# A GNN and mixture-of-experts kernel: weight products at the very start, experts begun beside the last scatters, and unused matmuls ahead of both

## What was changed

- W1 is loaded in four pieces right behind the first x; its products run for two experts at step -2, three at step -1 and three at step 0, where it was four each at steps -1 and 0. The constants and factors that they need are made first.
- 32 unused 128-column matmuls stand on either side of the transposes of the small rows, and 100 more ahead of the first tile's transposes.
- The conversion of adj moves ahead of the second normalization in ScalarE's step.
- The high and low halves of W1 are made at steps 3 to 7, those of W2 behind the last routing; the last b2 rows are split early and pass through DRAM.
- The low lists are taken in two parts: first the full tiles that the first six steps (`FIRST`) fill, then the rest. The table of tiles is made from three groups instead of two, before the last positions are known. The first eight pairs are loaded once six steps of scatters have landed; the padding of the lists' tails and the wait for the last two steps come behind those loads.
- The last batch's power runs on GpSimd behind one more step of scatters, and the positions of the batch before are made ahead of the last statistics.

```diff
...
+FIRST = STEPS - PAIR
+assert FIRST * G * P - (E - 1) * (P - 1) >= RING * P
 LAG = 2
+WARM = (32, 32, 100)
...
+        RING_AT = STEPS - SLOTS_SR
+        assert RING_AT * G + RING <= FIRST * G
+        R = SR[:].rearrange("p r g c -> p (r g) c")[:, RING_AT * G:RING_AT * G + RING]
...
+        FIRST_EXPERTS = (range(0, 2), range(2, 5), range(5, 8))
...
-            for n in range(2):
-                load_x(n)
-                load_adj(n)
+            load_x(0)
+            for k in range(HE):
+                sp.dma_start(w1f[:, 2 * k:2 * k + 2], W1[2 * k:2 * k + 2].rearrange("e d h -> d e h"))\
+                    .then_inc(w1_in[k], 16)
+            load_adj(0)
+            load_x(1)
+            load_adj(1)
             for n in range(2, SLOTS_X):
                 load_x(n)
-            sp.dma_start(w1f[:], W1.rearrange("e d h -> d e h")).then_inc(w1_in, 16)
-            for e in range(2):
-                sp.dma_start(w2f[:, e * 4:(e + 1) * 4], W2[e * 4:(e + 1) * 4].rearrange("e (c p) d -> p e c d", p=P))\
-                    .then_inc(w2_in, 16)
+            for k in range(2):
+                sp.dma_start(w2f[:, k * HE:(k + 1) * HE],
+                             W2[k * HE:(k + 1) * HE].rearrange("e (c p) d -> p e c d", p=P)).then_inc(w2_in[k], 16)
...
+            sp.wait_ge(b2_ready, 2)
+            for k in range(2):
+                sp.dma_start(b2parts[k], b2half[:, k]).then_inc(b2_out, 16)
+            sp.wait_ge(b2_out, 32)
+            sp.dma_start(b2t[0:2], b2parts[:, :, :]).then_inc(b2_in, 16)
             sp.wait_ge(consts, N_CONSTS)
             sp.dma_start(rows[PAD_SEG:PAD_SEG + P, :], padrow[:, :]).then_inc(padded[0], 16)
-            sp.wait_ge(fill_ready, 1)
-            pad_tails(sp, 0, E - 1, padded[0])
-            for n in range(STEPS - SLOTS_SR, STEPS):
+            for n in range(FIRST):
                 landed(sp, n)
-            sp.wait_ge(padded[0], 16 * E)
             sp.wait_ge(tab_ready, 7)
...
             for i in range(TURNS):
                 load(*at(i))
+            sp.wait_ge(fill_ready, 1)
+            pad_tails(sp, 0, E - 1, padded[0])
+            pad_tails(sp, E + 1, LISTS, padded[1])
+            for n in range(FIRST, STEPS):
+                landed(sp, n)
+            sp.wait_ge(padded[0], 16 * E)
...
+                pool.wait_ge(xlow_ready, n + 1)
...
-                if b is not None:
-                    pool.wait_ge(gap_ready, b + 1)
-                    pool.tensor_tensor(rt[:, 7], euler[:], rt[:, 6], ALU.pow).then_inc(ex_ready, 1)
+                if b is not None and b < BATCHES - 1:
+                    power(b)
+                if j == STEPS + 1:
+                    power(BATCHES - 1)
...
+            def keep_w1(experts_of):
+                for e in experts_of:
+                    act.wait_ge(w1_product, e + 1)
+                    nc.scalar.activation(w1f[:, e], bank[(RK, LG)[e % 2]], ACT.Copy).then_inc(w1_kept, 1)
+            def adjacency(n):
+                act.wait_ge(adj_in[n % 2], 16 * (n // 2 + 1))
+                if n >= 2:
+                    act.wait_ge(msg_done, 3 * (n - 1))
+                nc.scalar.activation(AF[:, n % 2], ADJ[:, n % 2], ACT.Copy).then_inc(adj_f32, 1)
...
+                if group(m) and group(j + 2):
+                    adjacency(j + 2)
...
+                if j == -2:
+                    adjacency(0)
+                    keep_w1(FIRST_EXPERTS[0])
                 if j < 0 and has_roots(j):
                     roots(j)
                 if -1 <= j <= 0:
-                    for e in range((j + 1) * 4, (j + 2) * 4):
-                        act.wait_ge(w1_product, e + 1)
-                        nc.scalar.activation(w1f[:, e], bank[(RK, LG)[e % 2]], ACT.Copy).then_inc(w1_kept, 1)
-                if 5 <= j < 5 + C:
-                    c = j - 5
+                    keep_w1(FIRST_EXPERTS[j + 2])
+                if 3 <= j < 3 + C:
+                    c = j - 3
                     act.wait_ge(scales_ready, 1)
                     nc.scalar.activation(w1h[c][:], w1f[:, :, c * P:(c + 1) * P], ACT.Copy, scale=sc[:, 3:4])\
                         .then_inc(high_ready, 1)
-                    nc.scalar.activation(w2h[c][:], w2f[:, :, c], ACT.Copy, scale=sc[:, 4:5])\
-                        .then_inc(high_ready, 1)
+                if STEPS - 1 <= j <= STEPS:
+                    for c in range((j - STEPS + 1) * 2, (j - STEPS + 2) * 2):
+                        nc.scalar.activation(w2h[c][:], w2f[:, :, c], ACT.Copy, scale=sc[:, 4:5])\
+                            .then_inc(w2_high, 1)
...
-            act.wait_ge(fill_ready, 1)
-            pad_tails(act, E + 1, LISTS, padded[1])
-            act.wait_ge(weights_ready, 1 + 2 * C)
+            act.wait_ge(w1_ready, C)
             act.wait_ge(tab_ready, 7)
...
+            def keep_busy(count, to):
+                for _ in range(count):
+                    mm(to, ones_b[:], ones_b[:], start=True, stop=True)
...
+                    pe.wait_ge(w1_in[e // 2], 16)
...
-                mm(bank[LG][:, 0:LISTS], ones_b[:], carry[:], start=False, stop=True).then_inc(total_done, 1)
+                mm(bank[LG][:, 0:LISTS], ones_b[:], carry[:], start=False, stop=True)
+                mm(bank[LG][:, LISTS:2 * LISTS], ones_b[:], carry[:], start=True, stop=True).then_inc(total_done, 1)
...
                 if j == -2:
+                    keep_busy(WARM[0], bank[2][:, 0:P])
                     small_columns()
-                if -1 <= j <= 0:
-                    w1_products(range((j + 1) * 4, (j + 2) * 4))
+                    keep_busy(WARM[1], bank[2][:, 0:P])
+                if -2 <= j <= 0:
+                    w1_products(FIRST_EXPERTS[j + 2])
...
-            pe.wait_ge(weights_ready, 1 + 2 * C)
+            pe.wait_ge(w1_ready, C)
...
+                if isinstance(i, int) and i == 1:
+                    pe.wait_ge(pos_ready, BATCHES)
...
+                if isinstance(i, int) and i == 0:
+                    pe.wait_ge(w2_ready, C)
+                    pe.wait_ge(b2_in, 16)
...
+            keep_busy(WARM[2], bank[3][:, 0:P])
...
-                v.wait_ge(consts, N_CONSTS)
+                v.wait_ge(consts, N_FACTORS)
...
+            def w1_low(c):
+                v.wait_ge(high_ready, c + 1)
                 stt(w1l[c][:], w1f[:, :, c * P:(c + 1) * P], sc[:, 3:4], w1h[c][:], ALU.mult, ALU.subtract)\
-                    .then_inc(weights_ready, 1)
+                    .then_inc(w1_ready, 1)
+            def w2_low(c):
+                v.wait_ge(w2_high, c + 1)
                 stt(w2l[c][:], w2f[:, :, c], sc[:, 4:5], w2h[c][:], ALU.mult, ALU.subtract)\
-                    .then_inc(weights_ready, 1)
+                    .then_inc(w2_ready, 1)
...
+            def table():
...
                 v.wait_ge(total_done, 1)
-                m = done(nc.vector.tensor_copy(cntf[:], bank[LG][:, 0:LISTS]))
-                done(ts(cnti[:], bank[LG][:, 0:LISTS], float(P - 1), None, ALU.add))
-                done.wait(m)
+                done(nc.vector.tensor_copy(cntf[:], bank[LG][:, 0:LISTS]))
+                done(nc.vector.tensor_copy(cnti[:, 0], bank[LG][:, LISTS:LISTS + E]))
+                m = done(ts(cnti[:, 1:3], two(bank[LG][:, 0:LISTS]), float(P - 1), None, ALU.add))
+                done.wait(m)
+                m = done(ts(cnti[:], cnti[:], 7, None, ALU.logical_shift_right))
                 tt(fill[:], cntf[0:1], rowb[0:1, :], ALU.add).then_inc(fill_ready, 1)
+                done.wait(m)
+                m = done(nc.vector.tensor_copy(ntf[:], cnti[:]))
+                done.wait(m)
+                mb = done(stt(base3[:, 1], ntf[:, 0], float(P), base3[:, 0], ALU.mult, ALU.add))
+                m = done(tt(ntf[:, 1], ntf[:, 1], ntf[:, 0], ALU.subtract))
...
+                m = done(ts(tw[:, 0, 1], tw[:, 0, 1], last[:, 0, E - 1:E], None, ALU.add))
+                done(ts(last[:, 1], last[:, 1], last[:, 0, E - 1:E], None, ALU.add))
+                done.wait(m)
+                m = done(tt(tw[:, 2, 0], tw[:, 0, 1], tw[:, 0, 2], ALU.subtract))
+                done.wait(m)
+                m = done(nc.vector.tensor_reduce(gap_col[:], tw[:, 2, 0], AX.X, ALU.max))
+                done.wait(m)
+                m = done(ts(gap_col[:], gap_col[:], float(APART - SLOTS), 0.0, ALU.add, ALU.max))
+                done.wait(m)
+                done(ts(tw[:, 0, 2], tw[:, 0, 2], gap_col[:], None, ALU.add))
+                m = done(ts(last[:, 2], last[:, 2], gap_col[:], None, ALU.add))
...
+                if j == -4:
+                    v.wait_ge(consts, N_EARLY)
+                    ts(centre, ident[:], -1.0 / P, None, ALU.add).then_inc(centre_ready, 1)
+                if j == -3:
+                    w1_factors()
                 if has_roots(j) and j < 0:
                     inverse_roots(j)
+                if j == -3:
+                    bias_parts()
+                    nc.vector.tensor_copy(ident16[:], ident[:]).then_inc(ident16_ready, 1)
...
```

(195 more changed lines are left out.)

52 lines of the change are left out of this document (17 added, 35 removed).

## The program it belongs to

```python
a = adj.astype(x.dtype)                       # 64 graphs of 128 nodes, 128 features
xn = layernorm(x)
messages = einsum('bij,biu->bju', a, xn @ W_msg) / max(sum(a, axis=1), 1)   # 0 where the degree is 0
x = x + relu(xn @ W_upd + messages + bias)
# mixture of experts: 8192 tokens, 8 experts, the best 2 of each token, H = 512
xt = layernorm(x)
top_p, top_idx = top_k(softmax(xt @ Wr + br), 2);  weights = top_p / top_p.sum(-1)
xn = layernorm(xt)
y_e = gelu((xn * ln_g[e] + ln_b[e]) @ W1[e] + b1[e]) @ W2[e] + b2[e]        # for each expert e
out = x + sum over the two chosen e of weights * y_e
```

## Where the time went without the edit

| what | us |
|---|---|
| median of 3 runs | 485.13 (480.61 to 487.26) |
| the profiled execution | 480.16 |
| its span | 478.3 |
| TensorE busy, whole span | 367.9 (77%) |
| TensorE busy 0 to 12 / 12 to 24 / 24 to 30 / 30 to 36 | 1.53 / 10.88 / 1.28 / 2.99 |
| TensorE busy 60 to 100 / 100 to 140 | 36.15 / 33.72 |
| TensorE busy 175 to 185 / 185 to 195 / 195 to 230 | 4.65 / 2.66 / 1.87 |
| TensorE busy 260 to 300 | 38.57 |
| transposes of every eighth pair in the chain | at 285.05 and 311.82 |
| one low half of a weight chunk on VectorE | 1.28 |

### One profiled run, no edit

One profiled execution on the slowest core, in us unless ns is written; L12 is line 12 of the kernel. 1 busy time (PEld: TensorE's weight loads), 2 busy tenths in 40 slices (PEclk: granted clock), 3 DMA queues, 4 the chain that ended last, 5 costly groups with the idle time before them and its releaser, 6 DMA issues.

```text
span 478.3 us, 13299 instructions
## 1 busy us (share of the span) xinstructions
PE 367.9 (77%) x4398; PEld 309.8 (65%) x4399; DVE 299.2 (63%) x931; ACT 268.4 (56%) x377; POOL 219.4 (46%) x246
## 2 busy tenths in 40 slices
PE   1939999978987934010599999999999999999771
PEld 1512647666665723000598989989898989899771
DVE  5469071999995699850265675656666667666631
ACT  4231548669569747000276667666676767677630
POOL 5000000021686447876045665556565665656534
PEclk9975799779678855555599999999999999999987
DMA  8921030213222022622536455545454443444201
GB/s 263 382 72 44 2 88 0 87 46 110 83 81 102 13 80 80 237 102 102 147 106 183 136 177 159 165 155 164 145 146 114 122 127 107 132 120 126 75 24 30
DMA packets 50069, 55.42 MB, mean 116 GB/s; under 512 B 6579, under 2 KB 42837, under 8 KB 50032
## 3 DMA queue, kind: packets, MB, share of 16 engines
q1 hardware_dynamic: 39760, 32.33, 23.7%
q0 software_dynamic: 8608, 21.51, 12.5%
q10 hardware_dynamic: 1664, 1.13, 0.8%
HBM read 31.42 MB, written 24.60 MB: 117 GB/s over the span
## 4 chain that ended last, share of the span: by engine, by line
PE 61%; ACT 11%; issue 8%; DVE 8%; POOL 8%; DMA 2%; SPq 0%; POOLq 0%; DVEq 0%; ACTq 0%
PE zz L820 8%; PE zz L696 7%; POOL rows L468 7%; PE zz L822 6%; PE zz L821 6%; PE msg L838 6%; PE msg L836 6%; PE msg L837 6%; ACT XN L598 3%; ACT XT L547 3%; PE bank L794 2%; PE msg L833 2%; PE msg L794 1%; PE zz L682 1%; DVE st L1028 1%
## 5 line engine op out<-in xcount | busy, mean ns | idle before, releaser
L624 ACT ACTIVATE zz<-zz,sc 128x1024 f32<-128x1024 f32 x69 | 75.1, 1088 | 116.9 <-PE zz L822 116.9
L820 PE MATMUL zz<-XN,w1h 128*128 128x128 f16 x552 | 101.3, 223 | 8.6 <-DVE XN L1317 4.2
L822 PE MATMUL zz<-XN,w1l 128*128 128x128 f16 x552 | 100.9, 222 | 0.0
L821 PE MATMUL zz<-XN,w1h 128*128 128x128 f16 x552 | 100.8, 222 | 0.0
L836 PE MATMUL msg<-w2h,w1f 128*128 x552 | 100.7, 221 | 0.0
L837 PE MATMUL msg<-w2l,w1f 128*128 x552 | 100.7, 221 | 0.0
L838 PE MATMUL msg<-w2h,ADJ 128*128 x552 | 100.7, 221 | 0.0
L496 POOL DMA_INDIRECT rows<-SR x70 | 68.6, 979 | 64.9 <-DVE SR L1312 54.1
L1304 DVE SCALAR_TENSOR_TENSOR ADJ<-zz,sc,w1f 128x1024 f16<-128x1024 f32 x69 | 88.0, 1275 | 12.2 <-ACT w1f L630 12.2
L504 POOL DMA_INDIRECT out_rows<-SR x68 | 66.5, 977 | 49.5 <-DVE SR L1312 37.7
L1312 DVE SCALAR_TENSOR_TENSOR SR<-msg,SR 128x128 f32<-128x128 f32 x138 | 41.9, 346 | 73.1 <-PE msg L838 72.0
(11 more groups left out here) (208 smaller groups left out, 607.8 us busy)
## 6 DMA issues: line engine op xcount, KB each, us to landing
SR<-rows SPq DMA_DIRECT2D x138, 132.0 KB, 2.4
X<-in_x SPq DMA_DIRECT2D x8, 512.0 KB, 3.8
ADJ<-in_adj SPq DMA_DIRECT2D x8, 512.0 KB, 3.5
w1f<-in_L_ffn_W SPq DMA_DIRECT2D x1, 2048.0 KB, 10.4
rows<-SR POOLq DMA_INDIRECT x70, 2.8
out_rows<-SR POOLq DMA_INDIRECT x68, 2.5
rows<-padrow SPq DMA_DIRECT2D x8, 132.0 KB, 2.6
rows<-SR,pos POOLq DMA_INDIRECT x64, 2.4
```

Of the source, the lines that this page charges most:

```text
L624: nc.scalar.activation(zz[u % 2][:], zz[u % 2][:], ACT.Gelu, scale=sc[:, 2:3]).then_inc(g_ready, 1)
L820: mm(z, wh, xt[:, u % DEEP, 2 * k], start=True, stop=False)
L821: mm(z, wh, xt[:, u % DEEP, 2 * k + 1], start=False, stop=False)
L822: last = mm(z, w1l[c][:, bass.ds(ex[k], 1), :], xt[:, u % DEEP, 2 * k], start=False, stop=True)
```

## Forecast, written ahead of the run

First part bound by TensorE, then ScalarE, VectorE and GpSimd in turn; second by TensorE, nearly idle between, where GpSimd's scatters set the end. 485.1 - 13 (start) - 20 (between parts) = 452 us, 8 in 10 between 438 and 467.

## On the chip

Faster: a run takes 8.4% less time than it did.

The changed kernel took 443.61 us (median of 4 runs, 440.55 to 446.13) against 483.82 us (480.61 to 487.26) of the kernel before: a ratio of 0.9165, 95% interval 0.9075 to 0.9255, so 40 us less. The forecast was 452 us with a range of 438 to 467.

A forecast was written before the change was run, and what follows sets the result against it.

The forecast's parts named there:

- 13 at the start: At the start: two experts' W1 products run near 12 us on a raised clock, so first logits come 13 us earlier.
- 20 between the parts: Between the two parts: net gain of 20 us, from 22 earlier and 2 by warm clock, less some 4 waiting.
- 17 us for the eight experts: At the start: eight experts of four W1 matmuls take about 17 us instead of 24.4.
- The later steps shift by as much: After the first logits: later steps depend on them in a chain and shift by the same 13 us.
- 22 us forecast to the first expert product: Between the parts: first up product waits for last positions, behind table and four low halves; about 210.5, 22 us earlier.
- Warm clock, 2 us: Between the parts: a warm clock brings 2 us more, beyond the 22 us.
- The ring of eight pairs: Expert part: eight pairs hold 26.8 us of work, scatters keep GpSimd until about 230; ninth pair waits some 4 us.
- the forecast's two terms: Expert part: 2 us gained by a warm clock, and some 4 us of waiting at the ninth pair.
- The strongest way to a slower kernel: Split lists add several 3.35 us pairs, GpSimd's backlog holds the ring many turns: about 496 us; slower by over 2%: 0.02.

## Afterwards

### Why the prediction was right, with two terms that offset each other

The measured 443.6 us lies in the range of 438 to 467, and the direction was right. But the forecast of 33 us less (13 at the start, 20 between the parts) met 35.8 us less in the profiled pair and 40 in the medians with errors of opposite sign: 8 us too little ahead of the counts of rows per list, 5 too much behind them. That they offset is luck.

**The main cause.** The kernel works in two parts, and TensorE used to stand idle at the very start and between the parts; work of its own now fills some of both places. The larger gain is the experts begun while GpSimd still makes the last 16 scatters. With the first loads made to wait for all eight steps of scatters again, and nothing else undone, the kernel took 469.3 us instead of 443.6. The other gain is having the layer norm's factors for W1 ready at 13.7 us instead of 33.0, so that TensorE multiplies W1 in a stretch where it had stood idle. With the factors late again it took 460.3 us. The needed work was also busy for 12.9 us less (355.0 us against 367.9, without the unused matmuls), since more of the first part ran at the higher of the two clocks: the eight experts' W1 products took 19.4 us instead of 24.3 in the chain. So of the 35.8 us, 22.9 are time without needed work and 12.9 are needed work done faster.

**Start: first logits 13 us earlier forecast, 15.9 measured** (68.95 to 53.10 us). The mechanism was right, and the size is within what the clock does from one execution to the next: in the five profiled executions with this same start, the first logits came between 53.1 and 57.1 us, which is 11.9 to 15.9 earlier. The forecast's 17 us for the eight experts were 19.4, because the granted clock was back at half for the last of them (0.58 from 48 to 50 us, 0.50 from 50 to 52, with TensorE busy without a break).

**"The later steps shift by as much": wrong.** The stretch from the first logits to the end of the counts shrank by another 5.3 us (122.5 to 117.2), and stayed at 116 to 118 us in all six variants. It is not the earlier conversion of adj: put back, the stretch was 116.5 us. Of the 5.3 us, 2.2 stand at the last routing (from the start of the last logits to the last count product 13.1 us before, 10.9 after), which lost two low halves ahead of it. The maximum of W1 also no longer stands in one 4.4 us reduction in the chain at step 1. No run isolated these, so the cause of the 5.3 us is open.

**Between the parts: 22 us forecast to the first expert product, 21.5 measured**, but for a partly wrong reason. The forecast had the last positions wait for VectorE's four low halves of W2. In the changed kernel's trace VectorE finished those halves at 184.1 us and then stood 2.8 us for GpSimd's power (the exponential in the routing weights), which took 7.1 us there. In the kernel before it took 3.1:

```profile
190.89 3.13 POOL L488 TENSOR_TENSOR rt<-euler,rt 128x16 f32<-128x16 f32 x1
...
191.14 1.28 DVE L1011 SCALAR_TENSOR_TENSOR w2l<-w2f,sc,w2h 128x1024 f16<-128x1024 f32 x1
```

With the halves moved behind the positions the power took 2.9 us. So the halves did delay the positions, and 2.8 us of it by slowing GpSimd and not by their own length. The Trainium skill, "SBUF — State Buffer", section "Who interferes with whom", says that a VectorE instruction with two inputs in SBUF contends with a GpSimd instruction that reads SBUF; these halves have two such inputs, and the 7.1 against 2.9 us agree. How long such a block lasts is less plain: in the kernel before, one low half ran beside the same power (the two rows above), and the power took 3.1.

**Warm clock, 2 us: not gained.** In the changed kernel, which runs 100 unused matmuls ahead of the experts, TensorE reached the ninth pair of tiles 21.2 us behind its first product; without them it took 22.2. But there it has to wait for GpSimd, 5.7 us with them and 4.4 without, and the kernel took 444.8 us without them, the same. The forecast added the clock's gain and the ring's wait as if both counted; they lie on parallel branches, and only the later one counts.

**The ring of eight pairs: 4 us of wait forecast, 5.7 measured.** The mechanism was right, its sizes were not. GpSimd was done with the scatters at 209.6 us, 39 us after the counts, about where the forecast had it (38 after). But TensorE came to the ninth pair's transposes 21.2 us behind the first product and not 26.8, since the transposes run ahead of the products of their pair; and GpSimd's first write, its landing and the load took another 7.1 us (209.6 to 216.7), for which the forecast has no term of its own. After the wait the granted clock was 0.54 from 216 to 223 us, and the tenth pair followed in 5.7 us where it had taken 3.6 before. At the tenth pair the changed kernel was 6.8 us further from its first product than the kernel before (5.69 us of wait and 2.14 of slower work, less 1.06 that it had been ahead), and 6.8 us further at the end; the forecast's two terms gave 2 more.

So between counts and end the gain was 14.7 us and not 20, and ahead of the counts it was 21.2 and not 13. The strongest way to a slower kernel, extra pairs of tiles and a backlog over many turns of the ring, did not come: 138 tiles were loaded in both kernels, and up to 260 us TensorE waited once for the ring.

### What to carry to other kernels

When a later phase is started beside the end of an earlier one, ask which engine is still bound to the earlier one and how long the buffers last without it. Here the gain was the early start (21.5 us) less what came back at the end of the ring (6.8 us), and a faster clock ahead of that wait bought nothing. Take the moment at which the consumer first asks for the refilled buffer from the trace (21.2 us behind the first product, not eight whole turns of 3.35 us), and add the write, its landing and the load to the moment at which the producer is free. Preparation that needs only weights fits into the first idle stretch, and its inputs (here a few columns and factors on VectorE) have to be pulled forward with it. Check stretch by stretch even when the total comes out right.

### What the runs showed of the hardware

TensorE's granted clock fell while it was busy without a gap. In the changed kernel, by windows (stretch, its length, busy us and instructions by engine, then the granted clock, DMA share and GB/s):

```profile
46.00:48.00 2.00, 2.00 (x5) 0.59 (x4) 1.97 (x13) 1.95 (x5) 0.00 (x0) 1.00 0.00 0
48.00:50.00 2.00, 2.00 (x3) 0.50 (x2) 2.00 (x3) 0.60 (x1) 0.00 (x0) 0.58 0.00 0
50.00:52.00 2.00, 2.00 (x3) 0.50 (x2) 1.86 (x8) 0.00 (x0) 0.00 (x0) 0.50 0.00 0
```

The engine was working through 512-column float32 products of W1, half of them with an operand of only eight rows, and the same pair of instructions went from 1.12 to 2.07 us. The clock is then 1.2 GHz of 2.4. The Trainium skill, "TensorE: Matmul & The Clock Gate", section "What's actually happening", ties the low state to an idle engine; here it came under full busy time, in five of the profiles at places from 33 to 48 us, and the first logits lay up to 4 us apart between executions of kernels with the same start (53.1 to 57.1 us). The measurement decides: here the clock fell without an idle stretch ahead of it.

GpSimd's indirect DMAs are slowed by VectorE's halves too: with the halves of W2 behind the positions, the first two scatters, beside them, took 1.82 and 2.01 us, and those after them 0.96.
